# Cross-attention core: softmax sums over pairs of key blocks added on GpSimd, V and sums issued behind the scores

### Which function is being tuned?

```python
scale = 1.0 / np.sqrt(Dh)
attn = jax.nn.softmax(jnp.einsum('bnhd,bmhd->bhnm', q, k) * scale, axis=-1)
o = jnp.einsum('bhnm,bmhd->bnhd', attn, v).reshape(B, N, C)
```

### Which lines change?

V and the sums get separate semaphores. `sums` no longer multiplies each key block's exponentials with ones: GpSimd adds those of two key blocks, head by head, into `acc` (two buffers), and one matmul per head and pair multiplies that with ones, at the end of an odd step and two steps behind its pair. The exponentials have three buffers in place of two, and the exponential that overwrites one waits for `values` and for GpSimd. In a step with pieces, up to two pieces come ahead of the second two scores, the others behind them, and `values` after all of these; in a step without, `values` stays between the scores. The two accumulators are copied out at different steps.

```diff
-    STEPS = 2
+    STEPS = 3
...
     probs = g.xt[:, :, :].rearrange("p k (a n) -> p (k a) n", n=S)
+    probs = [probs[:, 0:HPC, :], probs[:, HPC:2 * HPC, :], st.sbuf("probs2", [P, HPC, S])]
+    acc = st.sbuf("acc", [P, 2, HPC, S])
...
+                mm.then_inc(pv_made, 1)
+
+            def sums(pair):
+                i, n = divmod(pair, nkt // 2)
+                pe.wait_ge(paired, HPC * (pair + 1))
+                if n == 0 and i >= 1:
+                    pe.wait_ge(total_taken, i)
                 for h in range(HPC):
-                    mm = nc.tensor.matmul(g.ps[h * DH:(h + 1) * DH, 7, :], g.ones[:, 0:DH],
-                                          probs[:, HPC * (step % STEPS) + h, :], start=(kb == 0), stop=(kb == nkt - 1))
-                mm.then_inc(pv_made, 1)
+                    mm = nc.tensor.matmul(g.ps[h * DH:(h + 1) * DH, 7, :], g.ones[:, 0:DH], acc[:, pair % 2, h, :],
+                                          start=(n == 0), stop=(n == nkt // 2 - 1))
+                mm.then_inc(sums_made, 1)
...
                 score(i, kb, 0)
                 score(i, kb, 1)
-                for m in ahead[0:1]:
+                for m in ahead[0:2]:
                     packs.piece(nc, g, pe, i + 1, m)
-                if step >= 1:
+                if step >= 1 and not ahead:
                     values(step - 1)
                 score(i, kb, 2)
                 score(i, kb, 3)
-                for m in ahead[1:2]:
-                    packs.piece(nc, g, pe, i + 1, m)
-                if step >= 1:
-                    sums(step - 1)
                 for m in ahead[2:]:
                     packs.piece(nc, g, pe, i + 1, m)
+                if step >= 1 and ahead:
+                    values(step - 1)
+                if step >= 3 and step % 2 == 1:
+                    sums(step // 2 - 1)
             values(NI * nkt - 1)
-            sums(NI * nkt - 1)
+            sums(NI * nkt // 2 - 1)
...
-                if step >= STEPS:
+                if step >= STEPS and h == 0:
                     act.wait_ge(pv_made, step - STEPS + 1)
+                    act.wait_ge(paired, HPC * ((step - STEPS) // 2 + 1))
...
+            for pair in range(NI * nkt // 2):
+                a, b = 2 * pair, 2 * pair + 1
+                for h in range(HPC):
+                    pool.wait_ge(exp_done, HPC * b + h + 1)
+                    if h == 0 and pair >= 2:
+                        pool.wait_ge(sums_made, pair - 1)
+                    nc.gpsimd.tensor_tensor(acc[:, pair % 2, h, :], probs[a % STEPS][:, h, :], probs[b % STEPS][:, h, :],
+                                            ALU.add).then_inc(paired, 1)
```

More of the change, by code:

```diff
@@ L525, in cross_core @@
     probs = g.xt[:, :, :].rearrange("p k (a n) -> p (k a) n", n=S)
+    probs = [probs[:, 0:HPC, :], probs[:, HPC:2 * HPC, :], st.sbuf("probs2", [P, HPC, S])]
+    acc = st.sbuf("acc", [P, 2, HPC, S])
     total = st.sbuf("total", [P, S])
     st_made, exp_done = st.sem("st_made"), st.sem("exp_done")
-    pv_made, taken = st.sem("pv_made"), st.sem("taken")
+    pv_made, paired, sums_made = st.sem("pv_made"), st.sem("paired"), st.sem("sums_made")
+    ot_taken, total_taken = st.sem("ot_taken"), st.sem("total_taken")
     inverted, normed = st.sem("inverted"), st.sem("normed")
@@ L560, in values @@
                 if kb == 0 and i >= 1:
-                    pe.wait_ge(taken, 2 * i)
+                    pe.wait_ge(ot_taken, i)
                 for h in range(HPC):
-                    nc.tensor.matmul(g.ps[h * DH:(h + 1) * DH, 6, :], v[:, b, kb, c * P + h * DH:c * P + (h + 1) * DH],
-                                     probs[:, HPC * (step % STEPS) + h, :], start=(kb == 0), stop=(kb == nkt - 1))
-            def sums(step):
-                kb = step % nkt
+                    mm = nc.tensor.matmul(g.ps[h * DH:(h + 1) * DH, 6, :],
+                                          v[:, b, kb, c * P + h * DH:c * P + (h + 1) * DH],
+                                          probs[step % STEPS][:, h, :], start=(kb == 0), stop=(kb == nkt - 1))
+                mm.then_inc(pv_made, 1)
[4 more added lines that the diff above has]
+                    pe.wait_ge(total_taken, i)
                 for h in range(HPC):
-                    mm = nc.tensor.matmul(g.ps[h * DH:(h + 1) * DH, 7, :], g.ones[:, 0:DH],
-                                          probs[:, HPC * (step % STEPS) + h, :], start=(kb == 0), stop=(kb == nkt - 1))
-                mm.then_inc(pv_made, 1)
+                    mm = nc.tensor.matmul(g.ps[h * DH:(h + 1) * DH, 7, :], g.ones[:, 0:DH], acc[:, pair % 2, h, :],
+                                          start=(n == 0), stop=(n == nkt // 2 - 1))
+                mm.then_inc(sums_made, 1)
             for step in range(NI * nkt):
@@ L600, in exp, with take_ot, take_total @@
                 act.wait_ge(st_made, HPC * step + h + 1)
-                if step >= STEPS:
+                if step >= STEPS and h == 0:
                     act.wait_ge(pv_made, step - STEPS + 1)
-                nc.scalar.activation(probs[:, HPC * (step % STEPS) + h, :], g.ps[:, 4 + h % 2, :],
-                                     ACT.Exp).then_inc(exp_done, 1)
-            def take(i):
+                    act.wait_ge(paired, HPC * ((step - STEPS) // 2 + 1))
+                nc.scalar.activation(probs[step % STEPS][:, h, :], g.ps[:, 4 + h % 2, :], ACT.Exp).then_inc(exp_done, 1)
+            def take_ot(i):
                 act.wait_ge(pv_made, nkt * (i + 1))
+                nc.scalar.activation(ot[:, i, :], g.ps[:, 6, :], ACT.Copy).then_inc(ot_taken, 1)
+            def take_total(i):
+                act.wait_ge(sums_made, nkt // 2 * (i + 1))
                 if i >= 1:
                     act.wait_ge(normed, i)
-                nc.scalar.activation(total[:, :], g.ps[:, 7, :], ACT.Copy).then_inc(taken, 1)
-                nc.scalar.activation(ot[:, i, :], g.ps[:, 6, :], ACT.Copy).then_inc(taken, 1)
+                nc.scalar.activation(total[:, :], g.ps[:, 7, :], ACT.Copy).then_inc(total_taken, 1)
             for i in range(NI):
@@ L619, in _ @@
                     if kb == 0 and i >= 1:
-                        take(i - 1)
-            take(NI - 1)
+                        take_ot(i - 1)
+                    if kb == 1 and i >= 1:
+                        take_total(i - 1)
+            take_ot(NI - 1)
+            take_total(NI - 1)
         @block.gpsimd
@@ L626, in _ @@
                 packs.put_ones(nc, n)
+            pool.wait_ge(packs.ones_done, SLOTS)
+            for pair in range(NI * nkt // 2):
[6 more added lines that the diff above has]
+                                            ALU.add).then_inc(paired, 1)
         @block.vector
@@ L631, in invert @@
                 if n == 0:
-                    dve.wait_ge(taken, 2 * i + 1)
+                    dve.wait_ge(total_taken, i + 1)
                 part = slice(n * P, (n + 1) * P)
@@ L637, in norm @@
                 dve.wait_ge(inverted, S // P * (i + 1))
-                dve.wait_ge(taken, 2 * i + 2)
+                dve.wait_ge(ot_taken, i + 1)
                 nc.vector.tensor_tensor(ot[:, i, :], ot[:, i, :], total[:, :], ALU.mult).then_inc(normed, 1)
```

### Where does the old version spend its time?

One profiled execution on the slowest core, in us unless ns is written; L12 is line 12 of the kernel. 1 busy time (PEld: TensorE's weight loads), 2 busy tenths in 40 slices (PEclk: granted clock), 3 DMA queues, 4 the chain that ended last, 5 costly groups with the idle time before them and its releaser, 6 DMA issues. The chain is left out here.

```text
span 3235.3 us, 43297 instructions
## 1 busy us (share of the span) xinstructions
PE 2887.4 (89%) x14622; PEld 1843.5 (57%) x14622; DVE 1324.9 (41%) x2132; ACT 1032.4 (32%) x2385; POOL 901.1 (28%) x866
## 2 busy tenths in 40 slices
PE   7987989995798688799959989999998898999997
PEld 3553433334686355488848845555555756777772
DVE  3475346655211247544442255555554450111115
ACT  1462425552111146333310034444443201222220
POOL 2352210001111126154421145554554002112116
PEclk9899999996799889899989989999999979999998
DMA  2332532400796233244334341212110108999996
GB/s 88 75 83 104 160 88 60 85 6 32 261 320 231 92 79 79 83 143 144 134 110 148 88 140 66 80 65 81 65 66 22 32 17 288 338 331 342 340 302 206
DMA packets 307135, 442.65 MB, mean 137 GB/s; under 512 B 34658, under 2 KB 168162, under 8 KB 307012
## 3 DMA queue, kind: packets, MB, share of 16 engines
q1 hardware_dynamic: 278596, 369.72, 37.0%
q0 software_dynamic: 13440, 44.05, 4.2%
q10 hardware_dynamic: 14976, 27.27, 2.4%
HBM read 327.58 MB, written 88.08 MB: 128 GB/s over the span
## 5 line engine op out<-in xcount | busy, mean ns | idle before, releaser
L1668 PE MATMUL ps<-moe_blocks_xgt,moe_blocks_w 128*128 128x128 f32 (+1 forms) x3072 | 364.8, 277 | 6.7 <-DMA moe_blocks_b1s<-rb_cols 4.9
L1668 PEld LDWEIGHTS ps<-moe_blocks_xgt,moe_blocks_w 128*128 128x128 f32 (+1 forms) x3072 | 350.5, 184 | 12.9 <-issue 8.2
L2498 POOL TENSOR_TENSOR normed<-normed,xa_core_rinv 128x257 f32<-128x257 f32 (+1 forms) x256 | 266.0, 1061 | 274.5 <-DVE xa_core_rinv L2429 274.5
L1650 PE MATMUL ps<-moe_blocks_w,moe_blocks_ht 128*128 128x512 f32 (+1 forms) x624 | 284.9, 593 | 0.0
L2465 ACT ACTIVATE normed<-ps,xa_core_nmax 128x257 f32<-128x257 f32 (+1 forms) x256 | 173.8, 685 | 324.9 <-DVE xa_core_nmax L2424 324.5
L2424 DVE TENSOR_REDUCE xa_core_nmax<-ps 128x1 f32<-128x257 f32 (+1 forms) x256 | 164.5, 684 | 251.3 <-PE ps L2375 251.3
L1739 DVE COPY moe_blocks_y<-ps 128x512 f32<-128x512 f32 x104 | 72.0, 692 | 458.5 <-PE ps L1650 458.5
L2375 PE MATMUL ps<-xa_core_k,xa_core_q 128*128 128x512 f32 x512 | 245.4, 603 | 13.7 <-DVE xa_core_k L2414 11.7
L511 POOL TENSOR_TENSOR sa_w<-sa_w,sa_core_rinv 128x256 f32<-128x256 f32 (+3 forms) x128 | 159.2, 1253 | 241.9 <-DVE sa_core_rinv L458 241.9
L2401 PE MATMUL ps<-xa_core_pt,xa_core_v 128*128 128x512 f32 x512 | 225.2, 593 | 0.7 <-DVE xa_core_pt L2437 0.7
L724 DVE TENSOR_REDUCE xa_nmax<-ps 128x1 f32<-128x1024 f32 x128 | 153.4, 1216 | 86.7 <-PE ps L715 86.2
(11 more groups left out here) (305 smaller groups left out, 5290.0 us busy)
## 6 DMA issues: line engine op xcount, KB each, us to landing
moe_blocks_w<-L_ffn_rw SPq DMA_DIRECT2D x80, 704.0 KB, 6.2
moe_blocks_w<-L_ffn_rw SPq DMA_DIRECT2D x80, 512.0 KB, 7.1
moe_blocks_w<-L_ffn_w SPq DMA_DIRECT2D x24, 1408.0 KB, 7.7
moe_y<-moe_blocks_y ACTq DMA_DIRECT2D x104, 256.0 KB, 6.3
sa_packed<-sa_parts SPq DMA_DIRECT2D x192, 128.0 KB, 2.4
k_raw<-xa_kq_raw SPq DMA_DIRECT2D x64, 256.0 KB, 2.0
v_rows<-normed SPq DMA_DIRECT2D x64, 256.0 KB, 2.3
xa_core_k<-k_raw SPq DMA_DIRECT2D x32, 512.0 KB, 4.6
```

Source lines behind the costliest of these rows:

```text
L1650: mm = nc.tensor.matmul(g.ps[:, 6 + s % 2, :], ht[0:fn, s % 2, f, :], w2s[s][0:fn, f, :], start=(f == 0), stop=(f == NF - 1))
L1668: mm = nc.tensor.matmul(g.ps[0:fn, 2 + s % 2 + 2 * half, f * P:(f + 1) * P], w1s[s][:, k, half * F + f0:half * F + f0 + fn], xgt[:, s % 2, ...
L2498: ins = nc.gpsimd.tensor_tensor(prob[:, n % PR, lo:hi], prob[:, n % PR, lo:hi], rinv[:, n % PR, m:m + 1].to_broadcast([P, hi - lo]), ALU.mult)
```

### What were the times without the change?

| | |
|---|---|
| median of 3 runs | 3237.55 us (3236.19 to 3245.85) |
| the profiled execution, its own time | 3237.17 us |
| its span in the profile | 3235.3 us |
| TensorE busy, whole span | 2887.4 us (89%) |
| VectorE, ScalarE, GpSimd busy | 1324.9, 1032.4, 901.1 us |
| the core of layer 0's cross-attention | about 456 to 741 us of the span |
| in 500 to 735 us of it: TensorE, ScalarE, VectorE, GpSimd busy | 230.4, 129.8, 144.3, 0 us |

### Faster or slower?

The kernel needs nearly the same time, 0.49% less.

The changed kernel takes 3221.7 us (median of 6, 3214.91 to 3226.15) against 3238.16 us before (median of 6, beside it on the chip): ratio 0.9951, 95% interval 0.9935 to 0.9966, 16.5 us less. The profiled execution took 3222.15 us, its span is 3220.4 us.

A forecast was written before the change was run, and what follows sets the result against it. The prediction took TensorE to bound the first cross-attention's core. Its terms, 24 - 5 + 1.5 - 2, came to about 18 to 20 us saved, giving 3218 us, range 3209 to 3231.

The forecast's parts named there:

- TensorE sets the pace: First cross-attention's core, about 456 to 741 us: TensorE goes without a gap, half a step taking 2.12 us.
- halving the sum matmuls is the gain: Core: all sum matmuls are 68 us of TensorE; about 1.0 us saved per pair of steps, 32 us at most.
- 24 us from the six middle groups: Six middle groups, four pairs each: one pass of sum matmuls less per pair, about 1.0 us each, gains 24 us.
- Five microseconds off for VectorE: Middle groups: VectorE, with 24 of a group's 30 us filled, runs three-piece steps late; about 0.8 us a group lost.
- Nothing gained in the first group: First group: its steps of four pieces are nearer VectorE's pace, so no gain.
- 1.5 us gained in the last group: Last group, no pieces: values wait behind scores, a pair goes from 6.6 to about 6.25 us; 1.5 gained instead of 4.
- 2 lost at the end: End of the core: waiting for GpSimd's last additions, then reciprocals and the product as before, costs 2 us.
- GpSimd keeps up: Core: an addition takes about 1.3 us, four 5.3 us, within a pair of steps of 6.2 to 7.5 us.
- The path to 3248 us: Core: additions beside VectorE take about 2.1 us, a pair about 9 us, the stage 290 us; chance of slower 0.06.

### Why the prediction came true, and where its parts were off

The forecast was 3218 us, within 3209 to 3231; it took 3221.7 us. The main cause is the forecast's own: TensorE sets the pace of this core and makes half as many sum matmuls, so the core went from 288.2 to 271.9 us. Below, a pass is the four matmuls with ones of one step or one pair of steps, one per head; a piece is the early scores of which VectorE takes a maximum; the turn is where TensorE transposes a group's maxima; and a middle group is one of the six between the first and the last.

- **That TensorE sets the pace, and that halving the sum matmuls is the gain: right, and the main cause.** With each sum matmul of a pair made twice and all else as changed, the core took 25.0 us more (296.9 against 271.9 us) and the kernel 3248.92 us. Each pass costs 0.85 us there. With the additions but the old order of pieces and values the kernel took 3226.91 us, about 10 us less than before.
- **24 us from the six middle groups, at 1.0 us a pass: the total is near, its make-up is not.** TensorE's busy time fell by 4.55 us a group, not 4.0. The four passes taken away are worth 3.40 of it; the remaining 1.15 comes from the order, which the sum counted only as a cost. With the order changed alone, at an unchanged number of matmuls, TensorE was busy 1.43 us a group less and the kernel took 3230.87 us against 3236.79. The trace shows where: values between blocks of 128 columns take 1.00 us, and with sums directly behind them the two take 1.85; scores and pieces gain as much by standing together.
- **Five microseconds off for VectorE (0.8 a group): right in kind, too small.** TensorE's time without work in a middle group rose by 1.44 us, and its waits for VectorE's maxima from 0.3 to 2.0 us. The prediction looked at the steps with three pieces only (0.9 us of waits now, in these steps and the one behind); the other half is the turn, 1.1 us a group. Two maxima with a product between them stand on VectorE just ahead of it, from 557.54 us on for a turn at 560.56, and the even step there has no sums to give it time. With sums behind every step, in the kernel with the order changed alone, the turn waited 0.2 us. With the reciprocals and the product cut away in the middle groups the turn waited 0.5 us, a middle group took 1.0 us less and the kernel 3215.37 us.
- The errors nearly cancel, and that is luck: 24 - 5 = 19 us were forecast for the middle groups, and 6 x 3.10 = 18.6 us were measured.
- **Nothing gained in the first group:** it took 1.9 us more in this profile. In the kernel with VectorE's reciprocals and product cut away in the later groups this group is the same program and took 40.4 us instead of 44.2; there the granted clock was 0.86 in 470 to 480 us, here 0.50, and before the change 1.00. So 3.8 us of this group go with when the clock rises; what order and additions do in it at one clock no run shows.
- **1.5 us gained in the last group and 2 lost at the end:** 0.35 us lost together (37.39 against 37.04). A pair of steps takes 6.42 us (forecast 6.25), and the last pass waits 1.57 us for GpSimd.
- **GpSimd keeps up: right up to that last pass.** Four additions take 5.0 us of a pair's 6.4 or more, and ScalarE never waited for them. The path to 3248 us supposed 2.1 us for an addition beside VectorE; with VectorE taking its maxima the additions took 1.28 us in the mean. Its own sum, 290 us for a stage of 285, would have made about 3243 us.

### What carries over to other kernels?

Where TensorE runs without gaps, count its passes, and price each from start to start with its neighbours as they will be: here a pass behind another of its shape took 0.85 us, and one that stood alone 1.00. When TensorE is relieved, work out at once which engine's rate its fixed points (here the turn of the maxima) will wait for; a third of the 4.55 us a group gained here went there. The partial sums of probabilities on GpSimd, which had been idle, cost TensorE only 1.6 us, at the very end: four additions take 5.0 us, and the shortest pair of steps 6.4.

### What did the runs show of the hardware?

**Changing between matmuls of 32 and of 128 columns costs TensorE about 0.15 us.** The products with V alone between scores took 1.00 us, these and the sums together 1.85, and each further pass of sums, in the kernel that makes every one twice, 0.85. With the old order a step with two pieces changes four times and takes 4.24 us; with the new order and the same matmuls it changes twice and takes 3.96. The Trainium skill ("TensorEngine Tiling (Array Packing)", Key Properties) says that changing the tiling mode drains the engine; this trace agrees, and puts a price on it.

**A product on VectorE slowed beside GpSimd's additions.** In the changed kernel's timeline, last group:

```profile
701.43 5.44 POOL L648 TENSOR_TENSOR xa_core_acc<-normed,xa_core_probs 128x512 f32<-128x512 f32 x4 [1.30 <-ACT xa_core_probs L612]
701.56 1.70 DVE L662 TENSOR_TENSOR xa_ot<-xa_ot,xa_core_total 128x512 f32<-128x512 f32 x1
```

The other seven products took 0.68 to 0.69 us and four additions 5.0; those products fell between the additions of two pairs or behind the last, as at 685.58 us, where the additions had ended at 685.03. In the kernel without additions on GpSimd all eight products took 0.68 to 0.69 us. The maxima, read from PSUM, kept their 1.21 us. The Trainium skill ("GPSIMD Engine Reference", Specifications) says that GpSimd shares its SBUF interfaces with VectorE, with contention for VectorE instructions that have two inputs in SBUF; the rows agree: the product has two, the maxima none. It is one product in each kernel with additions: 1.69 to 1.70 us in all four.

**The clock can fall inside a busy stage.** In the profiled execution of the kernel with the additions but the old order, a turn of the maxima after a wait of 1.32 us:

```profile
597.41 0.28 PE L752 MATMUL ps<-identity,xa_nmax 128*16 128x128 f32 x1 [1.32 <-DVE xa_nmax L747]
...
598.08 1.75 PE L566 MATMUL ps<-normed,xa_v 128*32 128x512 f32 x8
```

Stretches of that kernel, before and after this turn:

```profile
593.50:597.50 4.00, 2.68 (x17) 0.96 (x15) 3.49 (x4) 1.98 (x4) 0.89 (x1) 1.00 0.00 0
597.50:602.40 4.90, 4.90 (x22) 1.19 (x21) 0.28 (x1) 2.41 (x5) 3.62 (x3) 0.65 0.07 19
```

The granted clock fell from 1.00 to a mean of 0.65, so to the half level (1.2 GHz) for most of 4.9 us, the values took 1.75 in place of 1.07 us, and such a group took 34.1 to 34.2 us instead of 33.0. The changed kernel waits 1.1 us at its turns, and its clock stayed at 1.00 in its five middle groups. The length of the wait alone doesn't decide it: in the same execution an equal wait at an earlier turn was followed by no fall.

```profile
530.26 0.28 PE L752 MATMUL ps<-identity,xa_nmax 128*16 128x128 f32 x1 [1.32 <-DVE xa_nmax L747]
```

```profile
530.50:535.00 4.50, 4.19 (x25) 1.36 (x23) 0.28 (x1) 2.90 (x6) 3.51 (x3) 1.00 0.29 84
```
